# Weight rows loaded as three overlapping chunks, and the first tile of x first on its queue

### Which function is being tuned?

```python
def fp4_quant_dequant(x):              # blocks of 16 along the last dim
    xb = x.reshape(shape[:-1] + (shape[-1] // BLOCK, BLOCK))
    scale = jnp.maximum(jnp.max(jnp.abs(xb), axis=-1, keepdims=True) / 6.0, 1e-12)
    idx = jnp.searchsorted(_MID, jnp.abs(xb / scale))
    return (_GRID[idx] * jnp.sign(xb / scale) * scale).reshape(shape)

def fp4_linear(x, w):
    return jnp.einsum('bsk,nk->bsn', fp4_quant_dequant(x), fp4_quant_dequant(w))

def ffn(x, w_gate, w_up, w_down):      # w_gate, w_up: 352 x 128; w_down: 128 x 352
    return fp4_linear(_silu(fp4_linear(x, w_gate)) * fp4_linear(x, w_up), w_down)

x = x + 0.5 * ffn(_layernorm(x), w_gate, w_up, w_down)
x = x + attention(_layernorm(x), w_qkv, w_o)
x = x + 0.5 * ffn(_layernorm(x), w_gate, w_up, w_down)
```

### What does the change do?

Partition p of the 118 now holds rows p, 117 + p and 234 + p of w_gate and w_up, so that rows 117 and 234 are in two chunks each, and one request loads a weight. The transposes of the three chunks write columns 0 to 117, 117 to 234 and 234 to 351 of one bank, the shared column twice, and the evacuation is a plain copy of 352 columns. ScalarE's queue carries tile 0 of x and then w_up; the single rows' requests are gone from both queues.

```diff
--- before.py
+++ after.py
@@ -16,7 +16,8 @@
     FC = -(-FF // P)
     FP, LAST = FC * P, FF - (FC - 1) * P
 
-    WP = -(-FF // FC)
+    STEP_ROWS = FF // FC
+    WP = FF - (FC - 1) * STEP_ROWS
     HD, G = 8, 4
     H = w_o.shape[0] // HD
     J = H // G
@@ -264,11 +265,10 @@
                    lambda n: behind(WBIG_BANK[n], FP, WB)[0:(WP, WP, P)[n]], lambda n: weight(wscale, n, WB),
                    lambda n: weight(winv, n, WB), lambda n: weight(wscale, n, WB), lambda n: weight(wq, n, FP))
 
-        last_rows = lambda buf, n: cols(buf, n, FP)[WP - 1:WP].rearrange("p (c k) -> p c k", c=FC)
-        last_row = lambda w: w[FF - 1:FF, :].unsqueeze(1).to_broadcast([1, FC, P])
-
-        by_chunk = lambda ap, n: ap if n == 2 else ap.rearrange("k (c p) -> k p c", p=P)[:, 0:WP, :]
-        by_row = lambda ap, n: ap if n == 2 else ap[:, 0:FC * WP].rearrange("k (p c) -> k p c", c=FC)
+        three_rows = lambda w: bass.AP(w.tensor, w.offset, [[P, WP], [STEP_ROWS * P, FC], [1, P]])
+        rows_of = lambda buf, n: cols(buf, n, FP)[0:WP].rearrange("p (c k) -> p c k", c=FC)
+
+        w_cols = (FF, FF, FP)
         qx = Quant((s_xc, s_xmax, s_xscale, s_xinv, s_xdiv, s_xmag, s_xsum, s_xcode, s_xrs, s_xdeq),
                    lambda u: bank(XC_BANK[u], D), lambda u: cols(xa, u % NT, D), lambda u: bank(XBIG_BANK[u], D),
                    lambda u: cols(xt, u % NT, D), lambda u: behind(XBIG_BANK[u], D, XB), lambda u: cols(xscale, u, XB),
@@ -283,10 +283,8 @@
 
         @block.sync
         def _(sp):
-            whole = FC * (WP - 1)
             xv, xd = x_in.rearrange("(t p) d -> p t d", p=P), x[:, :].rearrange("p (t d) -> p t d", d=D)
-            sp.dma_start(wraw[0:WP - 1, 0:FP], w_gate[0:whole, :].rearrange("(p c) k -> p (c k)", c=FC)).then_inc(l_gate, 16)
-            sp.dma_start(last_rows(wraw, 0), last_row(w_gate)).then_inc(l_gate, 16)
+            sp.dma_start(rows_of(wraw, 0), three_rows(w_gate)).then_inc(l_gate, 16)
             sp.dma_start(xd[:, 1:NT, :], xv[:, 1:NT, :]).then_inc(l_xrest, 16)
             sp.dma_start(wraw[:, 2 * FP:2 * FP + FF], w_down).then_inc(l_down, 16)
             sp.dma_start(wqkv_sb[:, :], w_qkv).then_inc(l_wqkv, 16)
@@ -407,11 +405,8 @@
         @block.scalar
         def _(act):
             def load_weights():
-                whole = FC * (WP - 1)
-                act.dma_start(last_rows(wraw, 1), last_row(w_up)).then_inc(l_up, 16)
                 act.dma_start(x[:, 0:D], x_in[0:P, :]).then_inc(l_x0, 16)
-                act.dma_start(wraw[0:WP - 1, FP:2 * FP],
-                              w_up[0:whole, :].rearrange("(p c) k -> p (c k)", c=FC)).then_inc(l_up, 16)
+                act.dma_start(rows_of(wraw, 1), three_rows(w_up)).then_inc(l_up, 16)
 
             def load_table(n, function):
                 if n == 0:
@@ -424,7 +419,7 @@
 
             def evac_w(n):
                 act.wait_ge(*s_wT.done(n))
-                act.activation(by_row(cols(wT, n, FP), n), by_chunk(bank(W_BANK[n], FP), n), ACT.Copy,
+                act.activation(cols(wT, n, FP)[:, 0:w_cols[n]], bank(W_BANK[n], w_cols[n]), ACT.Copy,
                                scale=0.5 if n == 2 else 1.0).then_inc(s_wTe.of(n), 1)
 
             def evac(signal, of, n, dst, src):
@@ -539,7 +534,7 @@
 
             def block_max(q, n, *emptied):
                 if q is qw:
-                    dve.wait_ge((l_gate, l_up, l_down)[n], (32, 32, 16)[n])
+                    dve.wait_ge((l_gate, l_up, l_down)[n], 16)
                     if n == 2:
                         dve.wait_ge(w_padded, 1)
                 else:
@@ -778,11 +773,12 @@
                     pe.matmul(bank(place, P), ident[:, :], ident[:, :], start=True, stop=True)
 
             def transpose_w(n, *emptied):
-                rows = (WP, WP, P)[n]
+                rows, step = ((WP, STEP_ROWS), (WP, STEP_ROWS), (P, P))[n]
                 pe.wait_ge(*s_wdeq.done(n))
                 free(emptied)
                 for c in range(FC):
-                    ins = pe.transpose(bank(W_BANK[n])[:, c * P:c * P + rows], cols(wq, n * FC + c, P)[0:rows],
+
+                    ins = pe.transpose(bank(W_BANK[n])[:, c * step:c * step + rows], cols(wq, n * FC + c, P)[0:rows],
                                        ident[0:rows, 0:rows])
                 ins.then_inc(s_wT.of(n), 1)
```

### What does the profiler show before the change?

How to read it: one execution, slowest core, us unless ns; L and a number is a source line. 1 busy time by engine, 2 the same in 40 slices (tenths; PEclk the granted TensorE clock), 3 DMA queues, 4 the chain that set the end, 5 groups by cost and what they waited for, 6 DMA issues and landing times.

```text
span 75.8 us, 1426 instructions; the slowest of 8 cores (74.1 to 75.8 us)
## 1 busy us (share of the span) xinstructions
PE 65.2 (86%) x401; PEld 41.6 (55%) x401; DVE 55.8 (74%) x220; ACT 52.4 (69%) x131; POOL 43.2 (57%) x93
## 2 busy tenths in 40 slices
PE   0906997899899899879997999999999998599970
PEld 0905986555467669335453273256223576499960
DVE  0330799989999999999867457576437999999820
ACT  0341467854683899999999997999799347566330
POOL 5540279888749966649488950493244047674700
PEclk9999999999999999999999999999999999999999
DMA  0497100000000000000000000000000000000021
GB/s 5 114 172 202 36 0 0 0 0 0 4 4 0 13 0 0 0 0 0 0 0 0 0 0 0 13 0 0 0 0 0 0 9 0 0 0 0 29 75 35
DMA packets 1975, 1.35 MB, mean 18 GB/s; under 512 B 320, under 2 KB 1968, under 8 KB 1968
## 3 DMA queue, kind: packets, MB, share of 16 engines
q1 hardware_dynamic: 1688, 1.02, 5.4%
q10 hardware_dynamic: 280, 0.25, 1.8%
HBM read 1.00 MB, written 0.26 MB: 17 GB/s over the span
## 4 chain that ended last, share of the span: by engine, by line
PE 47%; DVE 17%; issue 15%; POOL 14%; ACT 3%; POOLq 0%; DVEq 0%
PE psum L936 13%; PE psum L924 6%; PE psum L878 5%; PE psum L841 4%; POOL wq L329 3%; PE psum L850 3%; PE psum L832 3%; POOL rstd L336 3%; POOL xq L329 2%; PE psum L944 2%; DVE psum L548 2%; DVE h L626 2%; POOL wa L323 2%; PE psum L818 2%; PE psum L824 1%
## 5 line engine op out<-in xcount | busy, mean ns | idle before, releaser
L507 ACT ACTIVATE probs<-psum 128x1024 f32<-128x1024 f32 x20 | 19.4, 1031 | 0.6 <-PE psum L924 0.6
L778 PE MATMUL psum<-ident 128*128 128x128 f32 x46 | 9.5, 346 | 1.9 <-POOL ident L309 1.9
L336 POOL TENSOR_TENSOR rstd<-vareps,half 128x1 f32<-128x1 f32 x8 | 4.4, 549 | 11.3 <-ACT square L464 11.3
L936 PE MATMUL psum<-probs,v_sb 128*32 128x512 f32 x80 | 10.2, 601 | 0.5 <-DVE o_tok L726 0.4
L778 PEld LDWEIGHTS psum<-ident 128*128 128x128 f32 x46 | 8.4, 256 | 2.4 <-POOL ident L309 1.9
L323 POOL TENSOR_TENSOR ha<-h,hinv 128x352 f32<-128x352 f32 (+2 forms) x10 | 6.6, 667 | 4.7 <-DVE hinv L558 4.5
L391 POOL TENSOR_SCALAR_AFFINE_SELECT probs<-probs 128x1024 f32<-128x1024 f32 x6 | 6.5, 1092 | 1.4 <-ACT probs L507 1.4
L832 PE MATMUL psum<-wT,xT 128*128 128x352 f32 (+2 forms) x20 | 6.8, 430 | 0.5 <-ACT xT L432 0.4
L924 PE MATMUL psum<-qT,kT 32*128 32x512 f32 x40 | 6.5, 493 | 0.7 <-DVE kT L585 0.7
L474 ACT ACTIVATE sg<-psum 128x352 f32<-128x352 f32 (+2 forms) x10 | 3.9, 402 | 3.9 <-PE psum L832 3.9
L329 POOL TENSOR_TENSOR hq<-ht,hscale 128x352 f32<-128x352 f32 (+2 forms) x8 | 5.0, 636 | 2.2 <-DVE ht L574 2.2
(11 more groups left out here) (130 smaller groups left out, 165.7 us busy)
## 6 DMA issues: line engine op xcount, KB each, us to landing
out<-x_out SPq DMA_DIRECT2D x4, 64.0 KB, 1.6
x<-x_in SPq DMA_DIRECT2D x1, 192.0 KB, 4.4
wraw<-in_L_ffn_w_down SPq DMA_DIRECT2D x1, 176.0 KB, 5.6
wraw<-in_L_ffn_w_gate SPq DMA_DIRECT2D x1, 175.5 KB
wraw<-in_L_ffn_w_up ACTq DMA_DIRECT2D x1, 175.5 KB
wqkv_sb<-in_L_attn_w_qkv SPq DMA_DIRECT2D x1, 96.0 KB, 5.3
x<-x_in ACTq DMA_DIRECT2D x1, 64.0 KB, 4.2
wo_sb<-in_L_attn_w_o SPq DMA_DIRECT2D x1, 64.0 KB, 4.8
```

Of the source, the lines that this page charges most:

```text
L336: pool.tensor_tensor(rstd[:, u:u + 1], vareps[:, u:u + 1], half[:, 0:1], ALU.pow).then_inc(s_rstd.of(u), 1)
L507: act.activation(probs[:, at:at + PAIR * J * P], psum[:, first:first + PAIR * 512], ACT.Exp, scale=ATT_SCALE).then_inc(s_exp.of(n), 1)
L778: pe.matmul(bank(place, P), ident[:, :], ident[:, :], start=True, stop=True)
L936: ins = pe.matmul(bank(PV_BANK[t])[g * ROWS:(g + 1) * ROWS, :], cols(v_sb, kt * G + g, ROWS), group_probs(m, g), start=m == FIRST_STEP[t], ...
```

### How fast was the old version?

| | us |
|---|---|
| median of 3 runs | 77.09 (76.52 to 77.64) |
| the profiled execution | 77.48 |
| its span, first to last instruction, slowest core | 75.8 (all cores 74.1 to 75.8) |
| busy: TensorE matmul / VectorE / ScalarE / GpSimd | 65.2 / 55.8 / 52.4 / 43.2 |

### What was expected?

The arrival of tile 0 of x was taken to bound the kernel where the change acts. Tile 0 3.04 us earlier, less 0.4 us for later gate weights, gave about 2.6 us: 77.09 less 2.6, so 74.5 us, range 73.6 to 76.0.

### What happened to the run time?

Run time went up by 11.7%.

With the change the kernel took 86.05 us (85.63 to 86.54, 4 runs) where the kernel before took 77.03 us (76.52 to 77.64): a ratio of 1.117, 95% interval 1.107 to 1.127. It is 9.0 us slower. The profiled execution's span is 84.2 us on its slowest core, core 5 (81.7 to 84.2 us over the cores), where before it was 75.8 us on core 6.

The account below looks back on a forecast made before the run.

Parts of the forecast that it names:

- the price of the new requests: Weight loads: three packets for one cost little, as small packets were no dearer by the byte (604 B 39 ns, 893 B 78 ns).
- the gate weights would come some 0.4 us later and the up weights in time: Start of kernel: gate maxima some 0.4 us later, taken off the gain; up weights, needed by about 6.1 us, requested 1.3 us earlier.
- tile 0 lands earlier when it is first on its queue: ScalarE's queue: tile 0 requested at about 0.81 us, 1.34 us earlier; TensorE starts it at about 3.33 us, 3.04 us earlier.
- a shift at the start reaches the end nearly whole: From the root at 8.91 us on: engines work in one fixed order with little slack, so tile 0's shift carries through.
- way to a slower kernel: Weight and tile 0 loads: tile 0 leaves no sooner, about 236 more packets per weight delay gate and up; about 78 us; slower 0.03.
- The start-up: ScalarE's queue: the 1.30 us issue is the queue's start-up, not the odd row's price, so tile 0 leaves no sooner.

### Why was the prediction wrong?

The forecast was 74.5 us (73.6 to 76.0), 2.6 us faster; the change made the kernel 9.0 us slower.

The main cause is the number of rows in the new weight requests. A request of 118 rows was served by 2 DMA engines, where the 117 rows of the old layout had 13. From 10 to 14 us of the new kernel the DMA share stood at 0.15 and 0.14, about two engines of sixteen, with 44 and 41 GB/s, and the block maxima of the up weights, which all later steps stand behind, started at 15.01 us instead of 8.70. With the same layout and each request cut into 112 and 6 rows, the kernel took 75.99 us (0.979 of the kernel before, 0.974 to 0.984); cut into 113 and 5 rows it took 95.17 us.

The Trainium skill states the rule for the number of engines (DMA: Bandwidth & Descriptors, "Why a DMA increments its semaphore by 16 and not by 1"): a request runs on the largest number of engines, up to 16, that divides the size of the slowest dimension (of those larger than 1) of both access patterns, and on the queues of SyncE and ScalarE only those engines post an increment, one each. The packet counts here agree for 128, 118, 117, 113 and 112 rows: 16, 2, 13, 1 and 16 completion packets, which are those of a queue less its packets of data.

The step that failed was the price of the new requests. The prediction argued that three packets for one cost little, because the mean packet of 604 bytes took 39 ns and that of 893 bytes 78 ns, and that the gate weights would come some 0.4 us later and the up weights in time. That small packets need not cost much held: small ones on 16 engines in the new layout (75.99 us) and large ones on 13 in the old (75.84 us), both with tile 0 first, took the same time. The reading behind it did not hold. With the old requests and only their order changed, the same 280 packets of ScalarE's queue took 1.0% of the engines' time instead of 1.8%, about 42 ns each, so the 78 ns had not been a price of their size; and the small packets of the 112-row cut took that queue 1.2%. (The 236 more packets per weight are 234: 354 against 117 + 3.) But a load takes the time of its packets divided by the engines that serve it, and this number was taken to stay as it was. It went from 13 to 2 for both weights. The profile before had it: ScalarE's queue counted 280 packets for 248 of data (128 + 117 + 3), and the 32 left over are 16 + 13 + 3 completions, one from each engine that served a request. On two engines the small packets then did cost something. With 118 partitions of one contiguous run each (and so other rows of the weights) the kernel took 83.81 us in one run, 6.3 us over the kernel before, against 9.0 us with three chunks a partition.

The step that tile 0 lands earlier when it is first on its queue held in kind and was too large. On the old rows, with nothing but tile 0 moved to the front of ScalarE's queue, the kernel took 75.84 us against 77.54, a gain of 1.7 us and not 2.6. The root of tile 0 started at 7.07 us on the slowest core instead of 8.91. The forecast let tile 0 land 2.52 us after its issue, as the gate weights had; with both in flight together TensorE started on it 3.72 us after (4.53 less 0.81), and the gate weights' maxima started at 5.05 us, 1.72 us later than before and not 0.4.

That a shift at the start reaches the end nearly whole was right: with only tile 0 moved, the 1.84 us of the root became 1.5 us of span (75.8 to 74.3). It also worked against the kernel, where the 6.31 us by which the up weights' maxima came later became 8.4 us of span, more than whole. TensorE, idle from about 8.6 to 15.9 us but for one product, was granted half its clock from about 12 to 25 us, and the stretch from the up weights' maxima to the first exponential took 2.16 us longer. That the clock is the cause of those 2.16 us is argued from the profile; no run held the clock up with the loads late. The cores bear it out. On cores 2, 4 and 7, which had the clock back between 18 and 20 us, TensorE's transpose of the quantised tile 0 came 20.8 us before the first exponential, as before the change; on the other five it came 22.4 to 22.9 us before it. Nor is it the new layout: cut at 112 rows, the same steps took 20.8 us on the six cores with a mean granted clock over 0.99, and 21.9 and 22.1 us on the two at 0.977.

The forecast's way to a slower kernel named 78 us, from a queue that is slow to start and from more packets. The start-up is refuted: as ScalarE's first request tile 0 took 0.38 us to issue, so the 1.30 us before had belonged to the single row written three times or to what ran beside it. That row took 0.79 us when it was sent third, so both may have had a part, and how much of each is open. That the engines of a request could be the limit was not among the ways considered, and so the chance of 0.03 for slower was far too small.

### What carries over to other kernels?

When a change alters the number of rows in a load, work out the number of engines before the price of a packet: the completion packets of the queue, its packets less those of data, tell it. Keep the partition count of a large load a multiple of 16, and where the layout needs another, send the multiple of 16 as one request and the rest as a second, which cost nothing here that could be measured (rows of 112 and 6 gave 75.99 us, the old rows 75.84, both with tile 0 first). Two changes in one step can hide each other: the order of the requests was worth 1.7 us, and the layout's request took it and 9 us more.

### What did the runs show of the hardware that was not expected?

With the requests cut at 113 rows one engine moved 18 to 20 GB/s in packets of 512 bytes. With 118 rows two engines moved 41 to 44 GB/s where most packets had 512 bytes, and 48 to 49 GB/s where half of them had 1,536 and the rest were smaller.

A request with many packets for few engines holds up the issue of the next one. Behind 354 small packets for two engines, SyncE's next request took 2.92 to 3.35 us to issue over the cores and the one after 0.70 to 1.58 us; behind 118 large packets for two engines these took 0.41 and 0.47 us. With 339 small packets for one engine and 15 for five, the two requests of a weight took 11.38 us on SyncE and 18.19 us on ScalarE, and with 336 for sixteen and 18 for six (cut at 112 rows) 0.83 to 0.93 and 1.13 to 1.19 us. A narrow request also delays the wide ones behind it, held up or not: the rest of x landed 3.3 to 4.9 us after its issue before the change, 9.3 to 10.5 us after it with the new requests, and 9.1 to 10.2 us after it with the 118 large packets, where its own issue took 0.41 us. That its parts on the two busy engines stand behind the narrow request is the likely reason and is not shown.

That TensorE ran at full clock can't be taken from a core's mean granted clock alone. On cores 0, 1, 3 and 6 of the kernel after, the profile states a mean of 1.000, yet TensorE's transpose of the quantised tile 0 took 0.45 us there, as on core 5, whose clock stood at 0.50 in that window, and 0.30 us on every core before the change.
